# Two 16-head attentions: a written-out order of steps, weighings in groups, one matmul for several heads' maxima

### What does this kernel compute?

```python
# first attention, H = 16, HD = 8, causal
scores = jnp.einsum('bhqd,bhkd->bhqk', q, k)
attn = softmax(jnp.where(causal, scores, -inf) / sqrt(HD))
ctx = jnp.einsum('bhqk,bhkd->bhqd', attn, v)
# second, H = 16, KPH = 4, not causal
scores = jnp.einsum('bhsk,bhtk->bhst', Q[..., :KPH], K) / sqrt(KPH)
ao = jnp.einsum('bhst,bhtv->bhsv', softmax(scores), V)
```

### What was edited?

Both attentions take their order from a string, one letter for each step; within a kind the steps keep their order. The last `late` jobs go from 3 to 2 in the first attention and stay 2 in the second. Heads whose maxima share a bank are made by one matmul with a three-dimensional operand. The top step starts from the queries already in `qp` instead of making them again from two parts, and does so ahead of its wait. The fill matmuls ahead of `sums` stay for the last job alone. The loads for later stages are issued one by one at the `max` steps instead of all at the first `out`, and the semaphore of the denominators becomes two.

```diff
-def attention_steps(jobs, late):
-    timed, made, last = [], set(), len(jobs) - 1
-    lagging = []
...
-            lagging.append(("weigh", n, c))
-            if len(lagging) > LAG:
-                timed.append((n + done / total, lagging.pop(0)))
...
-LAG = 2
+def attention_steps(jobs, late, plan):
...
+    streams = {
+        "k": keys,
+        "m": [("max", n, i) for n, job in enumerate(jobs) for i in range(len(job.maxima))],
+        "t": [("top", n, 0) for n in range(last + 1)],
+        "s": [("score", n, i) for n, job in enumerate(jobs) for i in range(len(job.tiles))],
+        "w": [("weigh", n, c) for n, job in enumerate(jobs) for c in job.chunks],
+        "o": [("out", n, 0) for n in range(last + 1)],
+        "r": [("reciprocal", n, 0) for n in spread],
+        "i": [("inverse", n, 0) for n in spread],
+        "l": [(kind, n, 0) for n in packed for kind in ("sums", "spread", "pack")],
+    }
+    ahead = {letter: iter(steps) for letter, steps in streams.items()}
+    steps = [next(ahead[letter]) for letter in plan.replace(" ", "")]
...
-                if kind == "out" and n == 0:
-                    for dst, src in ahead:
-                        sp.dma_start(dst, src).then_inc(s_ahead, 16)
+                if kind == "max" and n and loads:
+                    dst, src = loads.pop(0)
+                    sp.dma_start(dst, src).then_inc(s_ahead, 16)
...
-                    pe.matmul(w[:, 0:job.qw], hb.pick[:, 2, job.g], hb.hi[1][:, a], start=True, stop=False)
-                    last_pass = pe.matmul(w[:, 0:job.qw], hb.pick[:, 3, job.g], hb.lo[1][:, a], start=False,
-                                          stop=kind == "queries")
+                    else:
+                        pe.matmul(w[:, 0:job.qw], K.identr[:], qp[:, job.g, a], start=True, stop=False)
+                        if len(job.halves) == 2:
+                            pairs += 1
+                            pe.wait_ge(s_mx, pairs)
...
-                    for h in range(heads):
-                        q = job.q0 + P * c
-                        last = pe.matmul(w[:, keys * h:keys * h + keys], qp[:, job.g, q:q + P],
-                                         kpad[:, job.g, j + h, BANK * x:BANK * x + keys], start=True, stop=True)
-                    last.then_inc(banks.full[work[s][0]], 1)
+                    q = job.q0 + P * c
+                    pe.matmul(w[:, 0:heads * keys], qp[:, job.g, q:q + P],
+                              kpad[:, job.g, j:j + heads, BANK * x:BANK * x + keys], start=True, stop=True)\
+                      .then_inc(banks.full[work[s][0]], 1)
...
-                    K.fill(pe, 4, w)
+                    if n == last:
+                        K.fill(pe, 4, w)
...
+PLAN0 = ("kkkmkmmmkmmmkmmkmmkmmmmtmmkmsmsmsmskmmskmsmsmssmmmmwmswmmsmmmwmkmwkmmotmkmssmmsmsmsmsmsksmsswwrsmssmmsmsmsms"
+         "msmswwmsmmmssmsmwmsmsmssmmtwwwmssmsmksmsmmsmmossmsmwssmmsmmssmswssmmsmsiswwmsmssmmsmsmsmwwtrmmmssmmsmswwsmms"
+         "momsmsswmsimmssmsmmsmsmswwsmsmsmmsmsmsmswwsmsstmsrswssmmmsmswwsmsmsmsomsmsismwsmsrmmmssswwssmmmmsmsstmsssiwww"
+         "smsmssmsmmsmswwossstmssmsmwwssrmmsmsswwoissswssstswsrswwossslsisswlssslwwwolll")
+PLAN1 = ("kkkkmmkmmkmmmmkmmmkmmmmkmkmmtkmsmsmsmmsmsmwwmsmksmsmmmsmwwwsmsmmsmssmmstwwwsmsomsmmssmmsmwrwssmsmmswwwssmsm"
+         "mmssmstwwwsmmossmsmmsmswwwsmssmmmsmsiswwsstwssswrsswosswwsswslsiswwssslwssswlwwolll")
```

More of the change, by code:

```diff
@@ L358, in diagonal @@
         return self.causal and BANK * x + self.keys(c, x) == self.q0 + P * c + P
-def attention_steps(jobs, late):
-    timed, made, last = [], set(), len(jobs) - 1
-    lagging = []
[L366 to L374, removed]
-            lagging.append(("weigh", n, c))
-            if len(lagging) > LAG:
-                timed.append((n + done / total, lagging.pop(0)))
[L378 to L381, removed]
-    for n, job in enumerate(jobs):
[L383 to L397, removed]
@@ L400 @@
-MAX_FROM, MAX_TO, TOP_AT, KEYS_AT, RECIPROCAL_AT, INVERSE_AT = -0.3, 0.7, 0.8, 0.0, 0.1, 2.6
-LAG = 2
+def attention_steps(jobs, late, plan):
+    made, keys, last = set(), [], len(jobs) - 1
+    for n, job in enumerate(jobs):
+        keys += [("keys", job.g, x) for x in job.halves if (job.g, x) not in made] + [("queries", n, 0)]
+        made |= {(job.g, x) for x in job.halves}
+    spread, packed = range(last + 1 - late), range(last + 1 - late, last + 1)
+    streams = {
[11 more added lines that the diff above has]
+    steps = [next(ahead[letter]) for letter in plan.replace(" ", "")]
+    assert len(steps) == sum(len(x) for x in streams.values())
+    return steps
@@ L404, with attention_phase @@
 RING, OUTPUTS = 3, 4
-def attention_phase(nc, K, hb, tag, jobs, scale, late, ahead=(), clear=False):
+def attention_phase(nc, K, hb, tag, jobs, scale, late, plan, ahead=(), clear=False):
     ph = Phase(nc, tag)
@@ L428, in attention_phase @@
     s_st, s_p, s_pv, s_oe = (ph.sem(x) for x in ("scores", "exp_done", "weighed", "outputs_read"))
-    s_dn, s_rd, s_rr, s_ct = (ph.sem(x) for x in (
-        "denominators_spread", "reciprocals", "reciprocals_back", "context"))
+    s_dn = [ph.sem(f"denominators_spread{i}") for i in range(2)]
+    s_rd, s_rr, s_ct = (ph.sem(x) for x in ("reciprocals", "reciprocals_back", "context"))
     s_ctc = [ph.sem(f"context_packed{i}") for i in range(2)]
     s_ahead = ph.sem("ahead")
-    steps, last = attention_steps(jobs, late), len(jobs) - 1
+    steps, last = attention_steps(jobs, late, plan), len(jobs) - 1
     work = {s: banks.place(n) for n, s in enumerate(s for s in steps if s[0] in WORK_STEPS)}
@@ L454, in _ @@
         def _(sp):
+            loads = list(ahead)
             for kind, n, i in steps:
@@ L469, in _ @@
                     sp.dma_start(dn[:, n % 2, 0:qw // 32],
-                                 oe[n % OUTPUTS][ONE::32, 0:qw].rearrange("j (a f) -> j a f", a=32)).then_inc(s_dn, 16)
+                                 oe[n % OUTPUTS][ONE::32, 0:qw].rearrange("j (a f) -> j a f", a=32))\
+                      .then_inc(s_dn[n % 2], 16)
                 if kind == "reciprocal":
@@ L619, in _ @@
                     f = jobs[n].qw // 32
-                    dve.wait_ge(s_dn, 16 * (n + 1))
+                    dve.wait_ge(s_dn[n % 2], 16 * (n // 2 + 1))
                     dve.reciprocal(rd[:, 0:f], dn[:, n % 2, 0:f]).then_inc(s_step, 1)
@@ L642, in _ @@
                     a = slice(job.q0, job.q0 + job.qw)
[L643 to L648, removed]
-                    pe.matmul(w[:, 0:job.qw], hb.pick[:, 2, job.g], hb.hi[1][:, a], start=True, stop=False)
-                    last_pass = pe.matmul(w[:, 0:job.qw], hb.pick[:, 3, job.g], hb.lo[1][:, a], start=False,
-                                          stop=kind == "queries")
-                    if kind == "top":
+                    if kind == "queries":
+                        pe.matmul(w[:, 0:job.qw], hb.pick[:, 2, job.g], hb.hi[1][:, a], start=True, stop=False)
+                        last_pass = pe.matmul(w[:, 0:job.qw], hb.pick[:, 3, job.g], hb.lo[1][:, a], start=False,
+                                              stop=True)
+                    else:
[3 more added lines that the diff above has]
+                            pe.wait_ge(s_mx, pairs)
+                        else:
+                            for unit in range(max(0, len(job.maxima) - WORK), len(job.maxima)):
+                                banks.read(pe, work["max", n, unit])
                         for c in range(job.qw // P):
@@ L1454, in build @@
             small += [(w[:], t[f"rw{i}"]), (b[:], t[f"rb{i}"].partition_broadcast(P)), (rank[:], t[f"rank{i}"])]
-        attention_phase(nc, K, hb, "attn0", [Job(g, q0, qw, True) for q0, qw, g in CAUSAL_ORDER], HD ** -0.5, 3, small,
+        attention_phase(nc, K, hb, "attn0", [Job(g, q0, qw, True) for q0, qw, g in CAUSAL_ORDER], HD ** -0.5, 2, PLAN0, small,
                         clear=True)
@@ L1458, in build @@
         project_phase(nc, K, hb, "project1", 1, K.xto[:])
-        attention_phase(nc, K, hb, "attn1", [Job(g, 0, OWN, False) for g in range(G)], (HD // 2) ** -0.5, 2,
+        attention_phase(nc, K, hb, "attn1", [Job(g, 0, OWN, False) for g in range(G)], (HD // 2) ** -0.5, 2, PLAN1,
                         ex0.loads(t, 0))
@@ L1481 @@
 CAUSAL_ORDER = [(0, BANK, 0)] + [(BANK, BANK, g) for g in range(G)] + [(0, BANK, g) for g in range(1, G)]
+PLAN0 = ("kkkmkmmmkmmmkmmkmmkmmmmtmmkmsmsmsmskmmskmsmsmssmmmmwmswmmsmmmwmkmwkmmotmkmssmmsmsmsmsmsksmsswwrsmssmmsmsmsms"
+         "msmswwmsmmmssmsmwmsmsmssmmtwwwmssmsmksmsmmsmmossmsmwssmmsmmssmswssmmsmsiswwmsmssmmsmsmsmwwtrmmmssmmsmswwsmms"
+         "momsmsswmsimmssmsmmsmsmswwsmsmsmmsmsmsmswwsmsstmsrswssmmmsmswwsmsmsmsomsmsismwsmsrmmmssswwssmmmsmsstmsssiwww"
+         "smsmssmsmmsmswwossstmssmsmwwssrmmsmsswwoissswssstswsrswwossslsisswlssslwwwolll")
+PLAN1 = ("kkkkmmkmmkmmmmkmmmkmmmmkmkmmtkmsmsmsmmsmsmwwmsmsksmsmmmsmwwwsmsmmsmssmmstwwwsmsomsmmssmmsmwrwssmsmmswwwssmsm"
```

(1 more changed line is left out.)

### What does the profiler show before the change?

The page is one execution under the profiler, slowest core; times in us unless marked ns, Lnnn a source line. Parts: engine busy times, 40 slices in busy tenths (PEclk is TensorE's granted clock), DMA queues, the critical chain, the costliest instruction groups (busy, mean ns, idle before and its releaser), DMA issues. The chain is left out here.

```text
span 469.2 us, 7516 instructions; the slowest of 8 cores (464.7 to 469.2 us)
## 1 busy us (share of the span) xinstructions
PE 410.8 (88%) x2555; PEld 252.5 (54%) x2555; DVE 282.2 (60%) x736; ACT 244.3 (52%) x473; POOL 92.2 (20%) x136
## 2 busy tenths in 40 slices
PE   4879999999999998677899996978899889997992
PEld 2446556555545554344666563855564455544892
DVE  2379986869536611538777701645678978572533
ACT  1336475757677662533566773547384342324453
POOL 5181001121212421200000001304001475310000
PEclk9999999999999999998899999889799998999797
DMA  5101030100000000001116100972525000000000
GB/s 138 48 23 46 18 72 11 38 7 3 8 3 7 8 7 1 0 1 40 44 26 168 51 5 0 281 221 46 134 46 134 1 2 0 2 0 2 0 1 11
DMA packets 25721, 19.45 MB, mean 41 GB/s; under 512 B 11380, under 2 KB 22452, under 8 KB 25300
## 3 DMA queue, kind: packets, MB, share of 16 engines
q1 hardware_dynamic: 25252, 17.81, 14.9%
q0 software_dynamic: 432, 1.18, 0.8%
HBM read 11.75 MB, written 1.18 MB: 28 GB/s over the span
## 5 line engine op out<-in xcount | busy, mean ns | idle before, releaser
L551 ACT ACTIVATE attn_pr<-psum 128x512 f32<-128x512 f32 (+1 forms) x216 | 112.6, 587 | 50.0 <-PE psum L682 49.8
L610 DVE TENSOR_REDUCE attn_mx<-psum 128x1 f32<-128x512 f32 x128 | 82.7, 685 | 18.2 <-PE psum L670 17.7
L670 PE MATMUL psum<-kpad,qp 128*128 128x512 f32 (+3 forms) x256 | 87.6, 397 | 6.4 <-ACT qp L541 2.2
L682 PE MATMUL psum<-qp,kpad 128*128 128x256 f32 (+3 forms) x320 | 79.8, 336 | 1.8 <-ACT attn_pr L551 1.3
L606 DVE CUSTOM_DVE_ANT_0 psum<-psum,maskq_sb 128x128 f32<-128x128 f32 (+3 forms) x128 | 59.2, 520 | 28.1 <-PE psum L670 27.9
L670 PEld LDWEIGHTS psum<-kpad,qp 128*128 128x128 f32 x256 | 44.4, 192 | 47.0 <-issue 30.2
L682 PEld LDWEIGHTS psum<-qp,kpad 128*128 128x128 f32 x320 | 52.8, 190 | 23.9 <-ACT attn_pr L551 14.1
L695 PE MATMUL psum<-attn_pr,v 128*32 128x256 f32 (+3 forms) x640 | 61.3, 455 | 0.4 <-POOL attn_pr L508 0.2
L130 PE MATMUL psum<-maskq_sb 128*128 128x512 bf16 (+1 forms) x124 | 32.7, 417 | 6.0 <-PEq L67 3.9
L508 POOL TENSOR_SCALAR_AFFINE_SELECT attn_pr<-attn_pr 128x512 f32<-128x512 f32 x32 | 20.3, 634 | 81.4 <-ACT attn_pr L551 81.4
L1289 ACT ACTIVATE attn_p<-psum 128x512 f32<-128x512 f32 (+3 forms) x40 | 17.8, 468 | 31.0 <-PE psum L1405 30.9
(11 more groups left out here) (186 smaller groups left out, 635.6 us busy)
## 6 DMA issues: line engine op xcount, KB each, us to landing
ex_w<-in_w SPq DMA_DIRECT2D x44, 128.0 KB, 3.1
kpad<-attn_kc SPq DMA_DIRECT2D x52, 64.0 KB, 2.0
pick<-in_pick POOLq DMA_DIRECT2D x1, 1024.0 KB
attn_qa<-attn_qa SPq DMA_DIRECT2D x2, 512.0 KB, 4.2
attn_kb<-attn_ka SPq DMA_DIRECT2D x2, 512.0 KB, 4.6
attn_values<-attn_vs SPq DMA_DIRECT2D x2, 512.0 KB, 3.8
ex_w<-attn_values SPq DMA_DIRECT2D x2, 512.0 KB
ex_w<-in_x SPq DMA_DIRECT2D x2, 256.0 KB, 3.9
```

What stands on the lines that cost most here:

```text
L551: act.activation(pr[chunk_no[n, c] % RING][:, j:j + heads, a:a + w], tiles[at % TILES][:, 0:heads * w].rearrange("p (j q) -> p j q", q=w), ...
L610: last_read = dve.reduce_max(dst, w[:, 0:heads * keys].rearrange("p (j k) -> p j k", j=heads), AX.X, negate=True)
L670: last = pe.matmul(w[:, keys * h:keys * h + keys], qp[:, job.g, q:q + P], kpad[:, job.g, j + h, BANK * x:BANK * x + keys], start=True, sto ...
L682: last = pe.matmul(tiles[at % TILES][:, job.at(c, h)], kpad[:, job.g, j + h, P * c:P * c + P], qp[:, job.g, job.q0 + a:job.q0 + job.qw], s ...
```

### How long did it take before?

| what | value |
|---|---|
| time, median of 3 runs | 470.8 us (470.08 to 480.93) |
| span of the profiled execution, slowest core | 469.2 us (cores: 464.7 to 469.2) |
| that core's granted TensorE clock, mean | 0.958 |
| first attention, scores (L682) run | from 36.5 us |
| TensorE matmul busy | 410.8 us, 88% |
| VectorE busy | 282.2 us, 60% |
| ScalarE busy | 244.3 us, 52% |
| matmuls of maxima (L670) | x256, 87.6 us |
| matmuls of scores (L682) | x320, 79.8 us |
| matmuls of weighing (L695) | x640, 61.3 us |
| exponentials (L551) | x216, 112.6 us |

### What happened to the run time?

Faster: a run takes 7.2% less time than it did.

The kernel with the change takes 438.4 us (median of 4 runs), the kernel before 473.0 us (4 runs); the ratio is 0.928, 95% interval 0.9225 to 0.9335. The forecast was 459 us with 449 to 467: the direction was right, the gain was 34.6 us where 12 were forecast. One timed run of each kernel was disturbed (480.9 and 453.4 us): it is in the medians and left out of the ratio.

What follows compares the result with a forecast made beforehand. The prediction took TensorE to set the pace from 60 us to the end of the first attention, VectorE the first 36 us. Gains summed to 18 us; less 3 us there and 3 us for starved ScalarE left 12: 459 us, 449 to 467.

Steps and rivals of the forecast that it cites:

- From 60 us to the end of the first attention TensorE sets the pace: First attention from 60 us: TensorE is the limit, busy 38.8 of 40 us from 100 to 140 us.
- comes off the time nearly whole: A TensorE pass removed after 60 us shortens the kernel by nearly its full time; before that only in part.
- a ScalarE left short of scores by weighings in a row: With three score banks, two or three weighings in a row starve ScalarE, then TensorE waits for a bank: 3 us lost.
- The groups of weighings: Both plans: 80 weighings in roughly 50 groups, 30 fewer changes between full tiles and 32 columns, 6.5 us gained.
- The removed passes: Fewer TensorE matmuls for maxima, in the top step and for fills: 9.7 us gained.
- the maxima: One matmul for heads sharing a bank: 3.3 us over eight jobs, perhaps another 1.2 for two pairs of 256 keys.
- one pass less in each top step: Top step drops one pass of up to 512 columns in twelve jobs, 0.2 us each: 2.4 us gained.
- twelve fill matmuls: Fills ahead of sums steps: twelve go at 0.23 us each, 2.8 us gained.
- One job less whose denominators come back through matmuls: First attention: one job more takes its inverses by DMA, saving spreading, sums and packing, about 2 us net.
- The first 36 us: Start of kernel: leans on VectorE, 32.9 us busy against 32.3; some 3 us of the summed gain buy nothing there.
- The way to the other side: Each of some 30 groups starves ScalarE by 0.6 us, losing 18 us: 474 us; slower by over 2% given 0.05.

### Why was the prediction wrong: the order was worth 31 us, and the busy share hid it?

The main cause: the new order of steps, put alone into the kernel before, took it from 473.6 to 442.3 us, 31.3 us; the whole change took 34.6. The edits of the matmuls (with the loads spread out), put alone, gave 475.1 us. By the traces about 21 of those 31 us are waits between TensorE's matmuls that went away (distance from one start to the next, less the shortest that is usual for the shape), and 10 are changes of tiling (from the full array to the 32 columns of a weighing and back) and the steps of one job whose denominators no longer come back through matmuls. Which feature of the order removed the waits is shown in part only. Gathering its max steps (scores whose maxima VectorE takes) and its score steps (for ScalarE's exponential) into rows of up to four and three cost 15.5 us (454.0 against 438.4); breaking up its groups of weighings, 26 changes of tiling more, cost 9.0 us (447.4); both together cost 24.5 us (462.9). That says how much the new order loses when it is spoilt. The old order had no such rows: it changed 173 times between the two kinds in the first attention, the new one 181 times, the gathered one 91 times. It did have a second long row of max steps, eleven with one other step among them, which the new order has not; neither this nor the time at which a job's steps come was tried alone.

**The step that failed: "From 60 us to the end of the first attention TensorE sets the pace", and a pass removed "comes off the time nearly whole".** It was read from a busy time of 38.8 of 40 us. That number joins records of about 0.40 us that start as little as 0.23 us apart, so that a wait of 0.1 or 0.2 us between two of them leaves no gap. After the change TensorE is busy 40.0 of the same 40 us, and runs 286 matmuls where it ran 236, a seventh more by their columns. Taken start by start, the first attention held 35 us over what its matmuls and changes of tiling need, and now holds 20. TensorE was not full: it, VectorE and ScalarE waited for each other through the order and, as the waits read, the PSUM banks between them (four for maxima and other work, three for scores); with more or fewer banks the kernel was not run. The Trainium skill, "Perfetto Trace Analysis", section "Identifying the Most-Contended Engine", says that matmul busy share is no good measure of how near TensorE is to its limit, and names the share of peak arithmetic and the weight loads' busy share instead. The trace agrees: in the 40 us from 60 us on, the loads went from 22.2 to 24.9 us, while the matmuls' busy time went from 39.8 to 40.0.

**No term for the waits that the order takes away.** The sum gave the order only its groups of weighings, 6.5 us, and counted its effect on the other engines as a loss: 3 us for a ScalarE left short of scores by weighings in a row. The sign was wrong. In the first attention ScalarE's wait for scores fell from 35.0 to 21.9 us and VectorE's for the maxima of the diagonal tiles from 27.9 to 15.9. With the steps gathered both waits rose again, to 36.0 and 24.6 us. One way to read it: VectorE needs 0.69 us for a tile of maxima, ScalarE 0.60 for an exponential, TensorE 0.23 for either, so one of each in turn keeps both fed within four and three banks, while a row of four maxima fills the banks of the one and leaves the other with nothing. A row of six max steps in the kernel before (core 2) shows the extreme: it takes 3.25 us to the step behind it, where six matmuls of 0.23 us need 1.4, and only 0.71 us of the difference shows as idle time:

```profile
46.56 2.03 PE L670 MATMUL psum<-kpad,qp 128*128 128x512 f32 x5
48.74 0.50 PE L670 MATMUL psum<-kpad,qp 128*128 128x512 f32 x1 [0.15 <-DVE attn_mx L606]
49.81 0.47 PE L649 MATMUL psum<-qhi,pick 128*128 128x512 f32 x1 [0.56 <-DVE mz L616]
```

**The groups of weighings: right in kind and nearly in size.** A weighing multiplies the softmax weights of one chunk with the values; put in a row, several share one change of tiling. Forecast were about 30 fewer changes at 0.21 us, given as 6.5 us. There are 46 and 31 groups before, 29 and 17 in the new order, 31 fewer. From start to start a group costs 0.09 us on the matmul ahead of it (0.32 us to the weighing in place of 0.23), and a second weighing adds 0.86 us where one alone takes 1.00, together 0.23 us or some 7 us for the 31. Breaking up 26 groups cost more, 9.0 us, 0.35 each: by the traces 5.4 us are need and 4.2 waits that the moved steps bring. The Trainium skill, "TensorEngine Tiling (Array Packing)", section "Key Properties", says that a change of tiling mode drains TensorE. The trace agrees in so far as time is lost on both sides of a change, 0.09 and 0.14 us; the draining itself is in no record.

**The removed passes: 9.7 us forecast, nothing alone and about 4 on the new order.** They were counted as 4.5 us for the maxima, 2.4 for one pass less in each top step (which puts the maxima into the queries) and 2.8 for twelve fill matmuls (whose results nobody reads). The maxima were mis-sized from record lengths that overlap: from start to start, where nothing holds them up, four matmuls of 128 keys take 0.39 us and not 0.64, two of 256 keys 0.24, as much as one of 512 (0.23). So 3.3 us should have been 1.3, and 1.2 nothing (core 2 of the kernel before):

```profile
41.72 0.40 PE L670 MATMUL psum<-kpad,qp 128*128 128x256 f32 x2
41.96 0.40 PE L682 MATMUL psum<-qp,kpad 128*128 128x256 f32 x2
...
59.52 0.56 PE L670 MATMUL psum<-kpad,qp 128*128 128x128 f32 x4
59.91 0.45 PE L682 MATMUL psum<-qp,kpad 128*128 128x512 f32 x1
```

In the old order the edits left the time at 475.1 us: the need of the first attention fell by 4.2 us and the time over it rose by 6.4. On the new order they are the difference of 442.3 and 438.4 us, since there TensorE does come nearer to setting the pace. The fills were the clearest error: they stood where TensorE waited for the outputs anyway (0.93 us ahead of the sums once they were gone), and without them the granted clock in the last 22 us of the first attention was 0.82 on core 2, not 1.00, with stretches at the lower level of 1.2 GHz behind the idle time. With the fills put back the kernel took 473.6 us, and not the 477 that their own time would have made. One job less whose denominators come back through matmuls was counted as 2 us; no run has it alone. These terms and that one made up 11.7 of the 18 us of gain in the sum. That its sign came out right is owed to the order's groups of weighings, and otherwise to luck, for the passes alone gave nothing.

**The first 36 us** were read rightly as leaning on VectorE: it is busy 32.9 of 36 us before and 34.4 after.

**The way to the other side**, ScalarE starved by 0.6 us at each of some 30 groups, to 474 us, did not happen: breaking the groups up made the kernel slower, not faster, by 9 us.

The range, 449 to 467 us, was too narrow on the low side because every gain in the sum was a pass, a change of tiling or a late job taken away; the waits hidden between the records had no term.

### What carries over to other kernels?

Read a pipelined matmul engine by the distance from start to start against the shortest distance of the same shape, or by how much a stretch gets through, and not by its busy share; a stretch at 97% gave another seventh. Price a pass that is to be removed in the same way. Where one in-order engine feeds two others through few banks, the order of its steps is a resource by itself, worth 31 us of 474 here: rows of one consumer's steps cost time, and so do weighings that stand apart; but alternation alone was no recipe, since the slower order had nearly as much of it. Before counting a removed pass as time, look at what stood behind it: in front of a wait it is worth nothing, and filler there may keep the clock up.

### What did the runs show of the hardware beyond the forecast?

Two costs of the order that might have been one were additive within the spread of the runs: 9.0 us for more changes of tiling and 15.5 us for gathered steps, 24.5 us together.

Removing four fill matmuls ahead of a wait of 0.93 us was followed by a granted clock of 0.5 for parts of the next microseconds, and 32 small matmuls took 1.94 us in place of 1.08. On the eight cores the granted clock in the last 22 us of the first attention was 0.81 to 0.85 without the fills and 0.93 to 1.00 with them.

The short stage behind the second attention is longer for a lower clock too, but not for want of a fill. In the kernel after, from 247 to 254 us, its granted clock on core 2 was 0.53, where the like stretch before, 285 to 290 us, had 1.00, and the stage took 6.2 us in place of 3.7. With the new order alone, every fill kept, it took 5.3 us, at 0.68 on seven of the eight cores; in the old order with the matmul edits 5.3 us without the fills and 5.1 with them; in the kernel before seven cores had 1.00. What lowers the clock there stays open.
